# Spreads and retention scores of a hybrid layer computed in fp32r from rounded parts and remainders

### Which function is being tuned?

```python
# recurrent block: every head's v row is multiplied by k and scanned over time
kv = kt[..., :, None] * vt[..., None, :]
ot = jnp.einsum('bhk,bhkv->bhv', rt, S + bonus[None, :, :, None] * kv)
S = dt[..., None] * S + kv
...
# retention block
q, k = _xpos_rotary(q, k, s)
scores = jnp.einsum('bhid,bhjd->bhij', q, k) * decay
ret = jnp.einsum('bhij,bhjd->bhid', scores, v)
...
x = x + recurrent(layernorm(x)); x = x + ffn(layernorm(x))
x = x + retention(layernorm(x)); x = x + ffn(layernorm(x))
```

### Which lines change?

The projected v is rounded to fp32r by ScalarE as it leaves PSUM, and VectorE writes the remainder; a spread is two fp32r products (selector times rounded v, selector times remainder) into one bank. The selector planes are loaded by strips and rounded once. GpSimd adds the two parts of v where the bonus needs v whole. Key and query are rotated into one buffer each, rounded by ScalarE, and the remainder is written by GpSimd (key) and VectorE (query); a block of scores is three fp32r products (rounded x rounded, rounded x remainder, remainder x rounded), alternating between the two heads. The last of the four blocks is computed 256 columns wide instead of 128, the copy takes 128. To make room, key, query and the growth factors lose their second buffer, the buffer of the feed-forward values halves, and k is kept for three halves of a sequence instead of two sequences. All engines' lists are in a new order; one line of it is shown last.

```diff
-        kT, sg = [sba("kT0", [P, HF, T])], [sba("sg0", [P, HF, T])]
-        rT, dT, vT = ([sba(f"{n}{m}", [P, T]) for m in (2, 0, 1)] for n in ("rT", "dT", "vT"))
-        kT.append(sba("kT1", [P, HF, T]))
+        sg = [sba("sg0", [P, HF, T])]
+        halves = ("kT", F32), ("rT", F32), ("dT", F32), ("v_hi", F32R), ("v_lo", F32R)
+        thirds = [[sba(f"{n}{m}", [P, T], dt) for n, dt in halves] for m in range(3)]
+        kT, rT, dT, v_hi, v_lo = zip(*thirds)
...
-        CA = {n: sba("c_" + n, shape_of(n, "consts")) for n in ("sel_row", "sel_col", "head_sum", "head_mean", "head_center")}
-        rk, bv = (sba(n, [P, HF, T]) for n in ("rk", "bv"))
+        CA = {n: sba("c_" + n, shape_of(n, "consts")) for n in ("sel_col", "head_sum", "head_mean", "head_center")}
+        sel_row = sba("sel_row", [P, 4, P], F32R)
+        rk, bv = sba("rk", [P, T]), sba("bv", [P, HF, T])
...
-        f_val = sbb("f_val", [P, CC, T // 2])
+        f_val = sbb("f_val", [P, 2, T // 2])
...
-        qT = sbb("qT", [P, 2, T])
-        kB = sbb("kB", [P, 2, T])
+
+        kq = sbb("kq", [P, 2, T])
+        kq_hi = sbb("kq_hi", [P, 2, T], F32R)
+        kq_lo = sbb("kq_lo", [P, 2, T], F32R)
         vB = sbb("vB", [P, TT, H])
...
+
+            for g in range(4):
+                rows = slice(32 * g, 32 * g + 32)
+                load(sel_raw[rows], consts["sel_row"][rows, 4 * (g % 2):4 * (g % 2) + 4, :], loaded)
...
                 dst = vb.open(pe, ("vb", m, i), state_ready, i, m + 1)
                 if m % DV == 0:
                     if i == 0:
-                        pe.wait_ge(loaded, 16 * n_loads)
-                    pe.wait_ge(proj_ready.sem, proj_ready.at(i, ready_no[MV, hf]))
-                nc.tensor.matmul(dst[:], CA["sel_row"][rows, dv % 8, :], vT[turn_of(i, hf)][rows, :], start=True, stop=True)\
+                        pe.wait_ge(sel_ready, 1)
+                    pe.wait_ge(v_split.sem, v_split.at(i, hf + 1))
+                nc.tensor.matmul(dst[:], sel_row[rows, dv % 4, :], v_hi[turn_of(i, hf)][rows, :], start=True, stop=False)
+                nc.tensor.matmul(dst[:], sel_row[rows, dv % 4, :], v_lo[turn_of(i, hf)][rows, :], start=False, stop=True)\
                     .then_inc(vb_psum.sem, 1)
...
                 if jt == 0:
                     pe.wait_ge(k_ready.sem, k_ready.at(i, p + 1))
                     pe.wait_ge(q_ready.sem, q_ready.at(i, p + 1))
-                for e in range(2):
-                    rows = (LO, UP)[e]
-                    nc.tensor.matmul(dst[e][:, 0:T - jt * P], kB[rows, p % 2, jt * P:(jt + 1) * P], qT[rows, p % 2, jt * P:T],
-                                     start=True, stop=True).then_inc(sc_psum.sem, 1)
+                k, q = slice(jt * P, (jt + 1) * P), slice(sc_from(jt), T)
+                k_rest, q_rest = kq_lo[:, 0, :], kq_lo[:, 1, :]
+                for a, b in ((kq_hi[:, 0, :], kq_hi[:, 1, :]), (kq_hi[:, 0, :], q_rest), (k_rest, kq_hi[:, 1, :])):
+                    last = a is k_rest
+                    for e in range(2):
+                        rows = (LO, UP)[e]
+                        mm = nc.tensor.matmul(dst[e][:, 0:T - sc_from(jt)], a[rows, k], b[rows, q], start=b is not q_rest and not last, stop=last)
+                        if last:
+                            mm.then_inc(sc_psum.sem, 1)
...
+            def round_planes():
+                act.wait_ge(loaded, 16 * n_loads)
+                nc.scalar.activation(sel_row[:], sel_raw, ACT.Copy).then_inc(sel_ready, 1)
...
             def projected(n, hf, i):
                 act.wait_ge(proj_psum.sem, proj_psum.at(i, proj_no[n, hf]))
-                to = kT[i % 2][:, hf, :] if n == MK else (rT if n == MR else vT)[turn_of(i, hf)][:]
+                to = {MK: kT, MR: rT, MV: v_hi}[n][turn_of(i, hf)][:]
                 before = half_before(i, hf)
-                if n == MK and i >= 2:
-                    act.wait_ge(kv_ready.sem, kv_ready.at(i - 2, DV * (hf + 1)))
-                    act.wait_ge(rk_ready.sem, rk_ready.at(i - 2, hf + 1))
+                if n == MK and before:
+                    act.wait_ge(kv_ready.sem, kv_ready.at(before[0], DV * (before[1] + 1)))
+                    act.wait_ge(rk_ready.sem, rk_ready.at(before[0], before[1] + 1))
                 if n == MR and before:
                     act.wait_ge(rs_ready.sem, rs_ready.at(before[0], DV * (before[1] + 1)))
                 if n == MV and before:
                     act.wait_ge(vb_psum.sem, vb_psum.at(before[0], DV * (before[1] + 1)))
-                    act.wait_ge(bv_ready.sem, bv_ready.at(before[0], before[1] + 1))
+                    act.wait_ge(v_whole.sem, v_whole.at(before[0], before[1] + 1))
                 activation(to, front.bank(("proj", n, hf, i))[:], ACT.Copy, proj_ready)
 
             def low(i):
...
                 if c % 2 == 0:
                     act.wait_ge(norm.xT_psum.sem, norm.xT_psum.at(i, 2 * u + k + 1))
-                    if before:
-                        act.wait_ge(F_lo[before[0]].sem, F_lo[before[0]].at(before[1], 2 * before[2] + k + 1))
+                    if k:
+                        act.wait_ge(F_lo[norm].sem, F_lo[norm].at(i, 2 * u + 1))
+                    elif before:
+                        act.wait_ge(F_lo[before[0]].sem, F_lo[before[0]].at(before[1], 2 * before[2] + 2))
                 if c == 0:
...
-                activation(f_val[:, c, :], src, ACT.Identity, F_val[norm], **kw)
+                activation(f_val[:, c % 2, :], src, ACT.Identity, F_val[norm], **kw)
...
+            def round_kq(p, j, i):
+                total, rounded = ((k_sum, k_hi), (q_sum, q_hi))[j]
+                act.wait_ge(total.sem, total.at(i, p + 1))
+                if i or p:
+                    act.wait_ge(sc_psum.sem, 2 * TT * (i * PAIRS + p))
+                activation(kq_hi[:, j, :], kq[:, j, :], ACT.Copy, rounded)
...
-                    activation(AT[e][:, AT_AT[jt]:AT_AT[jt] + T - jt * P], late.bank(("sc", p, jt, e, i))[:, 0:T - jt * P], ACT.Identity,
+                    activation(AT[e][:, AT_AT[jt]:AT_AT[jt] + T - jt * P], late.bank(("sc", p, jt, e, i))[:, jt * P - sc_from(jt):T - sc_from(jt)], ACT.Identity,
...
+            def v_rest(hf, i):
+                at = turn_of(i, hf)
+                dve.wait_ge(proj_ready.sem, proj_ready.at(i, ready_no[MV, hf]))
+                tensor_tensor(v_lo[at][:], front.bank(("proj", MV, hf, i))[:], v_hi[at][:].bitcast(F32), ALU.subtract, v_split)
...
             def bonus_times_v(hf, i):
                 dve.wait_ge(bonus_psum.sem, bonus_psum.at(i, hf + 1))
-                if i:
-                    dve.wait_ge(cen_psum.sem, cen_psum.at(i - 1, hf + 1))
-                tensor_tensor(bv[:, hf, :], front.bank(("bonus", hf, i))[:], vT[turn_of(i, hf)][:], ALU.mult, bv_ready)
+                dve.wait_ge(v_whole.sem, v_whole.at(i, hf + 1))
+                tensor_tensor(bv[:, hf, :], front.bank(("bonus", hf, i))[:], bv[:, hf, :], ALU.mult, bv_ready)
...
-                pair = i * PAIRS + p - 2
-                if pair >= 0:
-                    dve.wait_ge(sc_psum.sem, 2 * TT * (pair + 1))
-                to = (kB, qT)[j][:, p % 2, :]
-                tensor_tensor(to, src[:], CB["cos"][:, 1 - j, :], ALU.mult, rot_cos)
                 if i or p:
                     ready = (k_ready, q_ready)[j]
                     dve.wait_ge(ready.sem, i * PAIRS + p)
+                tensor_tensor(kq[:, j, :], src[:], CB["cos"][:, 1 - j, :], ALU.mult, rot_cos)
                 nc.vector.stream_shuffle(tmp[:, j, :], src[:], swap).then_inc(rot_swap.sem, 1)
...
             def rotate_q(p, i):
                 tensor_tensor(tmp[:, 1, :], tmp[:, 1, :], CB["sin"][:, 0, :], ALU.mult, q_sin)
                 dve.wait_ge(q_sin.sem, q_sin.at(i, p + 1))
                 dve.wait_ge(rot_cos.sem, rot_cos.at(i, 2 * p + 2))
-                tensor_tensor(qT[:, p % 2, :], qT[:, p % 2, :], tmp[:, 1, :], ALU.add, q_ready)
+                tensor_tensor(kq[:, 1, :], kq[:, 1, :], tmp[:, 1, :], ALU.add, q_sum)
+
+            def rest_q(p, i):
+                dve.wait_ge(q_hi.sem, q_hi.at(i, p + 1))
+                tensor_tensor(kq_lo[:, 1, :], kq[:, 1, :], kq_hi[:, 1, :].bitcast(F32), ALU.subtract, q_ready)
...
+            def v_sum(hf, i):
+                pool.wait_ge(v_split.sem, v_split.at(i, hf + 1))
+                if i:
+                    pool.wait_ge(cen_psum.sem, cen_psum.at(i - 1, hf + 1))
+                elif hf == 0:
+                    pool.wait_ge(sel_ready, 1)
+                at = turn_of(i, hf)
+                tensor_tensor(bv[:, hf, :], v_hi[at][:].bitcast(F32), v_lo[at][:].bitcast(F32), ALU.add, v_whole)
...
-                tensor_tensor(kB[:, p % 2, :], kB[:, p % 2, :], tmp[:, 0, :], ALU.add, k_ready)
+                tensor_tensor(kq[:, 0, :], kq[:, 0, :], tmp[:, 0, :], ALU.add, k_sum)
+
+            def rest_k(p, i):
+                pool.wait_ge(k_hi.sem, k_hi.at(i, p + 1))
```

(76 more changed lines are left out.)

648 lines of the change are left out of this document (301 added, 347 removed).

### Where does the old version spend its time?

How to read it: one execution, slowest core, us unless ns; L and a number is a source line. 1 busy time by engine, 2 the same in 40 slices (tenths; PEclk the granted TensorE clock), 3 DMA queues, 4 the chain that set the end, 5 groups by cost and what they waited for, 6 DMA issues and landing times.

```text
span 810.2 us, 9343 instructions
## 1 busy us (share of the span) xinstructions
PE 777.1 (96%) x3154; PEld 407.7 (50%) x3154; DVE 537.6 (66%) x837; ACT 357.4 (44%) x650; POOL 530.7 (66%) x610
## 2 busy tenths in 40 slices
PE   8798999999999999988779999999999999999996
PEld 5233333332333333433457766676765676677555
DVE  4448999998999999999453454435453375433555
ACT  3257333861195216846863345134421535043512
POOL 3467989969798889988652774245651675246735
PEclk8899999998999999989889999999999999999998
DMA  9301000000000000110140000000020000020002
GB/s 346 144 0 54 0 1 1 0 1 0 1 2 0 1 0 1 53 52 27 51 165 1 14 14 27 0 1 21 8 78 0 14 14 2 0 78 14 14 0 104
DMA packets 10926, 26.39 MB, mean 33 GB/s; under 512 B 1152, under 2 KB 2048, under 8 KB 10496
## 3 DMA queue, kind: packets, MB, share of 16 engines
q1 hardware_dynamic: 10880, 25.80, 9.0%
HBM read 21.60 MB, written 4.19 MB: 32 GB/s over the span
## 4 chain that ended last, share of the span: by engine, by line
PE 85%; DVE 4%; ACT 3%; issue 3%; DMA 1%; POOL 1%; SPq 1%; DVEq 0%; ACTq 0%; POOLq 0%
PE bank L460 10%; PE bank L571 7%; PE bank L640 7%; PE bank L573 7%; PE bank L572 7%; PE bank L497 6%; PE bank L613 5%; PE bank L446 5%; PE bank L623 5%; PE bank L510 4%; PE bank L556 3%; PE bank L533 3%; PE bank L557 3%; PE bank L430 3%; PE bank L544 2%
## 5 line engine op out<-in xcount | busy, mean ns | idle before, releaser
L1368 POOL TENSOR_TENSOR St<-St,rT 128x512 f32<-128x512 f32 x128 | 149.0, 1182 | 19.2 <-DVE St L1156 18.7
L1156 DVE TENSOR_TENSOR_SCAN St<-dT,bank 128x512 f32<-128x512 f32 x128 | 152.7, 1211 | 2.0 <-PE bank L510 0.4
L1368 POOL TENSOR_TENSOR xm<-xm,xnT 128x512 f32<-128x512 f32 x92 | 107.0, 1179 | 38.1 <-DVE xm L1052 34.4
L1368 POOL TENSOR_TENSOR AT<-AT,c_causal 128x128 f32<-128x128 f32 x128 | 64.4, 523 | 49.5 <-ACT AT L771 48.4
L771 ACT ACTIVATE AT<-bank,c_shrink 128x512 f32<-128x512 f32 (+3 forms) x128 | 58.6, 529 | 82.0 <-PE bank L613 81.6
L771 ACT ACTIVATE xh<-x,sc 128x512 f32<-128x512 f32 x88 | 66.0, 784 | 61.5 <-DVE sc L1117 58.8
L1049 DVE TENSOR_TENSOR bank<-bank,kT 128x512 f32<-128x512 f32 x128 | 85.1, 685 | 3.6 <-PE bank L497 3.5
L1049 DVE TENSOR_TENSOR x<-bank,x 128x512 f32<-128x512 f32 x64 | 43.5, 685 | 49.1 <-PE bank L640 22.3
L1052 DVE SCALAR_TENSOR_TENSOR xm<-bank,vecs,delta 128x512 f32<-128x512 f32 x80 | 56.8, 738 | 21.0 <-PE bank L446 21.0
L497 PE MATMUL bank<-vT,c_sel_row 32*128 32x512 f32 x256 | 61.5, 642 | 0.7 <-DVE St L1156 0.5
L640 PE MATMUL bank<-wo_b,retT 128*128 128x512 f32 x128 | 56.9, 597 | 0.0
(11 more groups left out here) (156 smaller groups left out, 1569.6 us busy)
## 6 DMA issues: line engine op xcount, KB each, us to landing
grow_of<-c_in_grow SPq DMA_DIRECT2D x14, 256.0 KB, 3.0
x<-x_in SPq DMA_DIRECT2D x3, 1024.0 KB, 12.0
out<-x SPq DMA_DIRECT2D x3, 1024.0 KB, 5.0
w_wx<-w_in_wx SPq DMA_DIRECT2D x1, 1280.0 KB, 7.3
x<-x_in SPq DMA_DIRECT2D x2, 512.0 KB, 3.8
x<-w_in_wq SPq DMA_DIRECT2D x1, 1024.0 KB, 13.6
mish<-w_in_q_b SPq DMA_DIRECT2D x2, 512.0 KB, 3.7
mish<-w_in_k_b SPq DMA_DIRECT2D x2, 512.0 KB, 3.5
```

Of the source, the lines that this page charges most:

```text
L1156: nc.vector.tensor_tensor_scan(St[:, m % RING, 1:T + 1], dT[turn_of(i, m // DV)][:], vb.bank(("vb", m, i))[:], 0.0, ALU.mult, ALU.add)\
L1368: nc.gpsimd.tensor_tensor(dst, a, b, op).then_inc(sig.sem, 1)
```

### How fast was the old version?

| | before |
|---|---|
| median of 3 runs | 812.43 us (807.89 to 812.99) |
| profiled execution | 811.98 us, span 810.2 us |
| TensorE (PE) busy | 777.1 us (96%) |
| VectorE (DVE) busy | 537.6 us (66%) |
| GpSimd (POOL) busy | 530.7 us (66%) |
| ScalarE (ACT) busy | 357.4 us (44%) |
| mean granted TensorE clock | 0.97 |

### What was expected?

The prediction took TensorE to bound the kernel nearly everywhere, with VectorE almost as busy in the recurrence. From 812.4 us it took 6 for spreads and 8 for scores and added 6 given back: 804 us, range 788 to 820.

### What happened to the run time?

New time over old: 1.0119, so slower.

The change made the kernel slower: 820.05 us (median of 7 runs, 812.9 to 822.56) against 810.16 us (7 runs, 807.68 to 812.99), a ratio of 1.0119 with a 95% interval of 1.0094 to 1.0145. The forecast was 804 us. Ratios leave out executions more than 1.5% above the fastest of their kernel, which takes five of ten out of the second set of the changed kernel further down: over all its 17 executions its median span lies 9.3 us above that of the kernel before, without these five 7.6 us.

The account below looks back on a forecast made before the run.

Parts of the forecast that it names:

- The spreads give 6 us: Recurrence: fp32r spreads save about 0.4 us per four, 13 us of TensorE over 32 fours; 6 us gained for the kernel.
- VectorE's slack: Recurrence: VectorE has 20 us of slack and gets eight more subtractions, 5.5 us, which caps the spreads' gain.
- The scores give 8 us: Retention stage: fp32r scores save 0.5 us for each of 16, 8 us, all counting since TensorE has no gap.
- 6 us are given back at the end: End: single-buffered key and query with extra rounding and subtraction, and feed-forward halves sharing one buffer, cost 6 us.
- The strongest way to slower: Spreads and scores: fp32r products on strips and halves do not overlap, near 850 us; slower by over 1% given 0.21.

Follow-up runs that it names:

- the second set of the changed kernel: The changed kernel run again with nothing altered, for a second profile: 819.07 us (10 runs), ratio 1.0055 to the kernel before.

### Why was the prediction wrong?

**The main cause.** What the cheaper spreads saved came back as idle time of TensorE and as products at half its clock, and the new order and the halved buffer that came with them cost the 10 us. Built up in steps, each with its ratio to the kernel before measured beside it:

- The old products and buffers in the new order take 815.87 us, 1.0080 or some 6 us, at a median clock of 0.978.
- With the new spreads and the buffers they need it is 816.24 us, 1.0081, at 0.966: the same time. In the profiles of these two the retention block begins at 425.7 and 425.9 us. Up to there TensorE's busy time, with the part at half clock counted half, falls by 22 us (385.4 to 363.1). Its idle time grows by 9 us (27.8 to 37.1), and its busy time at half clock from 25.2 to 51.2 us, which costs 13.
- With the feed-forward buffer halved as well it is 819.30 us, 1.0136, at 0.964. Its interval overlaps that of the step before; the profiles show it at the end, 24.5 instead of 20.9 us.
- With the new scores, the whole change, it is 819 to 820 us, 1.0119, at 0.962.

The whole change beside the kernel before shows the clock's part again. TensorE's work shrank from 777.1 to 761.8 busy us, but other engines' waits filled the room: the rest of the span grew from 33.1 to 49.1 us. Over 51 executions of the kernel before and 17 of the changed one the median granted clock is 0.973 and 0.962, which is 43.6 and 62.0 us at 1.2 instead of 2.4 GHz. 18.4 us more at half speed, counted as half lost, are 9.2 us, and the median spans are 808.1 and 817.4 us, 9.3 us apart. At an equal clock the two kernels take about the same time: 787 us with half of the half-clock time taken off, and spans of 810.7 to 810.9 us in the changed kernel's three executions at a clock of 0.968 to 0.972, against a median of 809.3 us (806.5 to 811.7) in 25 executions of the kernel before.

**What cancels at an equal clock.** Up to the first product of the retention block the whole change gains about 4 us: with half of the half-clock time taken off, 399.3 and 400.4 us in the changed kernel's two profiles, 403.4 and 404.8 us in those of the kernel before. From that product to the end it loses 4.8 us: 389.3 to 389.5 us in its two profiles and in those of three runs that alter only what lies ahead, 384.6 us in both of the kernel before. The runs split this loss. The old products in the new order take 387.1 us there, and with the new spreads 387.2. With the buffer halved it is 390.6 us, and with the new scores 389.4. So there the new order costs 2.5 us, the halved buffer 3.4 us, and the new scores give 1.2 us back.

**What shows that the idle time moves the clock.** With products that no one reads put before TensorE's waits between 300 and 425 us, the clock of that stretch rose from 0.85 to 0.97 and the half-clock time of an execution fell from 62 to 28 us. The time came down to 815.8 us only, since the filling products displaced some useful ones. With the old fp32 products in the new order, TensorE's idle time went back to 35.2 us in the profile and the median clock to 0.978. In the two profiles of the changed kernel, 5.7 us apart, everything after the first retention product takes 389.4 us in both; ahead of it they differ in the time at the half clock, 37.5 against 17.1 us between 300 us and that product, and the same products keep TensorE busy for 382.6 against 378.7 us. The Trainium skill, "TensorE: Matmul & The Clock Gate", section "Why this matters for your kernels", advises against idle gaps between bursts of matmuls because the clock then drops to half. This case's traces agree in kind: 0.85 with 19.2 us idle, 0.97 with 9.6 us idle. The sum of the idle time alone does not settle the clock, though: the kernel before idles 33.1 us at 0.97, and the changed kernel's clock varies from 0.958 to 0.977 between executions of one program.

**The step that failed: TensorE's time saved was taken for the kernel's time saved.** The sum let the spreads gain 6 us and the scores 8 us and took off 6 us at the end. It had no term for the idle time that cheaper products leave on TensorE, none for the clock, which by the count above cost 9 us, and none for the new order of the lists, which alone made the kernel 6 us slower.

**"The spreads give 6 us": the price was right, what the path did with it was not.** That strips overlap in fp32r was right: eight products on four strips take 0.68 us, four fp32 spreads took 1.07 us. The Trainium skill, "TensorEngine Tiling (Array Packing)", section "Key Properties", says that tiles load weights and multiply in parallel; the 0.68 us agree. The forecast counted 32 groups of four; there were 40 groups before and 57 after, which took 63.5 and 47.3 us with the waits inside them. TensorE was busy 14 us less in the recurrence, 13 us were forecast. The prediction capped the gain at 6 us by VectorE's slack, and up to the retention block some 4 us of it came, at an equal clock; but it left the idle time out of the sum as if it were free. In the recurrence no single engine paces: giving TensorE 128 products back, 12 us, cost 6.4 us with the half-clock time counted out, and taking eight subtractions from VectorE, 5.5 us, gave nothing (819.9 us).

**"The scores give 8 us": mis-sized, it is about 1 us.** With the scores alone back as single fp32 products the kernel took 819.3 us against 819 to 820, and in the profile the retention block was 1.2 us longer. The forecast priced fp32 by the 1.13 us that a pair's matmuls last, 2.8 us for the four blocks. Counted from start to start, a pair took a median of 0.96, 0.74, 0.54 and 0.32 us for 512, 384, 256 and 128 columns, 2.56 us in all. In fp32r it takes 0.89, 0.63, 0.50 and 0.55 us, 2.57 us: three products per block save by columns, but the fourth block is twice as wide and every block begins with some 0.1 us or more of filling.

**A term left out: the new order.** The order was changed with the products and priced at nothing. With the old products in it the kernel took 815.9 us against 809.6 us. From the first retention product to the last output product the same products, less eight transposes of 1.0 us together, took 366.1 instead of 363.0 us, although TensorE had no gap to speak of and a clock of 1.00 in both.

**"6 us are given back at the end": about half, and from the other part.** The forecast charged 6 us for the longer chain of key and query and for the feed-forward halves that share a buffer. The longer chain cost nothing that could be measured. The halved buffer of the feed-forward values did: made whole again, with the scores undone, the kernel took 816.2 instead of 819.3 us, all of it in the last unit, where TensorE's wait fell from 4.74 to 2.42 us and the half-speed products behind it went away.

**The strongest way to slower**, some 850 us because fp32r products on strips and halves do not overlap, named the wrong mechanism: they do overlap.

**Open.** Why the new order makes the same products dearer in the retention block is not shown. Whether the cheaper products would gain in the old order was not tried: the kernel before has two buffers for the bonus factors in it, and the changed one has room for one. Why one program's clock differs from execution to execution stays open too. That the missing clock lies between 300 and 425 us is read from the two profiles of the changed kernel, which are faster than most of its executions, and from those of its variants. The half-clock time counted as half lost is an estimate: across executions of the changed kernel the span grew by 0.50 us for each us at the half clock, across those of the kernel before by 0.23.

### What carries over to other kernels?

Where several engines are each busy over 90% of a stage, as here, work taken from one can turn into its idle time, and on TensorE idle time can be charged a second time, as half-speed products after it. So look at the granted clock of each stage and of each execution beside the time, and price a cheaper product by what the next wait does with it. Price matmuls from start to start in a full queue, with the fill of each block, not by how long one lasts. Price a new order by itself: here it cost 4 us, like for like, in a stage without a gap. And compare two profiles from landmark to landmark, since equal spans can hide a gain and a loss.

### What did the runs show of the hardware?

- In a full queue a group of fp32 spreads on strips costs the same for one strip as for two (1.12 and 1.13 us, and 1.14 us for four), so ungrouping them is dear; in fp32r a group of one to four takes some 0.66 us.
- One program on one core varied by 2%, and mostly with the clock: spans of 805.2 to 823.5 us at mean clocks of 0.977 to 0.959, 785 to 790 us with half of the half-clock time taken off.
- A wait of 4.74 us near the end was followed by products 0.43 us apart, one of 2.42 us by products 0.23 us apart.
- The same products in another order, without a gap and at a clock of 1.00, took 366.1 instead of 363.0 us, eight transposes fewer included.
